# Attention scores from two float32r parts, two heads stacked in the array's 64-row halves

### What is the reference?

```python
x = x + 0.5 * lora_ffn(layernorm(x))
x = x + sparse_linear(layernorm(x))
x = x + 0.5 * lora_ffn(layernorm(x))
x = x + 0.5 * binary_ffn(layernorm(x))
x = x + attention(layernorm(x))
x = x + 0.5 * binary_ffn(layernorm(x))

def attention(x):                     # b=2, s=1024, H=32, HD=16
    q = rotary((x @ wq).reshape(b, s, H, HD))
    k = rotary((x @ wk).reshape(b, s, H, HD))
    v = (x @ wv).reshape(b, s, H, HD)
    scores = einsum('bqhd,bkhd->bhqk', q, k) / sqrt(HD)
    scores = where(tril, scores, finfo.min)
    probs = softmax(scores)
    return einsum('bhqk,bkhd->bqhd', probs, v).reshape(b, s, 512) @ wo
```

### What was edited?

- The parts of q and k are two, in float32r (the high one rounded, the low one the rest), in place of three in bfloat16. The cast to the middle part and GpSimd's subtraction for the low one are gone. The scratch in device memory is float32.
- Three products of parts are taken (high by high, low by high or high by low), so a head needs 48 contraction rows and not 96, and two more for the negated maximum and not three. Two heads stand in one tile, in rows 0 to 63 and 64 to 127, and their matmuls are issued one after the other into two PSUM banks.
- The causal part is added by matmuls of 64 columns in both directions; VectorE no longer adds a mask to the maximum scores. One `tensor_reduce` takes the maximum of two heads, over two banks. The ring has two such pairs of banks and not three single ones.
- The steps with keys on the partitions run over the first half of the queries and then the second; `o_bank` is one bank and not two, and `probs` has four smaller buffers. The value matmuls of a step come one step later, those of the last step in the next group.
- The negated maxima are split on GpSimd (two operations) and not on VectorE. All of `k_rows` is filled with ones by VectorE before the first load.
- The costs by which `woven` orders the work are changed with it.

```diff
-        parts = [sb(f"parts{p}", [P, 2, 3, TOK], BF16) for p in range(2)]
+        parts = [sb(f"parts{p}", [P, 2, 2, TOK], F32R) for p in range(2)]
...
-            def high_and_middle(N, n):
+            def high_part(N, n):
 
                 p = n % 2
                 act.wait_ge(rotated, N + (START + 1))
                 act.wait_ge(stored[p], (N - n) * (STORES // 2) + (n // 2 * STORES + START))
                 nc.scalar.copy(parts[p][:, :, 0, :], prod[p][:, 0:2, :]).then_inc(high, 1)
...
-                act.wait_ge(rest, N + (START + 1))
-                nc.scalar.copy(parts[p][:, :, 1, :], prod[p][:, 2:4, :]).then_inc(middle, 1)
...
-            def low_part(N, n):
-
-                p = n % 2
-                pool.wait_ge(middle, N + (START + 1))
-                nc.gpsimd.tensor_tensor(parts[p][:, :, 2, :], prod[p][:, 2:4, :], parts[p][:, :, 1, :], ALU.subtract).then_inc(low, 1)
...
-                nc.vector.tensor_tensor(prod[p][:, 2:4, :], prod[p][:, 0:2, :], parts[p][:, :, 0, :], ALU.subtract).then_inc(rest, 1)
+                nc.vector.tensor_tensor(parts[p][:, :, 1, :], prod[p][:, 0:2, :], parts[p][:, :, 0, :].bitcast(F32), ALU.subtract).then_inc(rest, 1)
...
-ROWS = 6 * HD
+ROWS = 3 * HD
 NEG = -3.0e38
+SIDE = P // 2
...
-    NBANK = 3
+    NSCORE = 3
+    NRING = 2
+    NPROB = 4
...
-        q_rows = [sb(f"q_rows{i}", [P, GH, S], BF16) for i in range(NBUF)]
-        k_rows = [sb(f"k_rows{i}", [P, GH, S], BF16) for i in range(NBUF)]
+        q_rows = [sb(f"q_rows{i}", [P, GH // 2, S], F32R) for i in range(NBUF)]
+        k_rows = [sb(f"k_rows{i}", [P, GH // 2, S], F32R) for i in range(NBUF)]
         v_rows = [sb(f"v_rows{i}", [P, QT, GH, 32]) for i in range(NBUF)]
-        probs = [sb(f"probs{i}", [P, GH, S]) for i in range(2)]
+        probs = [sb(f"probs{i}", [P, GH, D]) for i in range(NPROB)]
...
-        scores = [ctx.enter_context(nc.psum_tensor(f"att_scores{i}", [P, D], F32)) for i in range(NBANK)]
-        ring = [ctx.enter_context(nc.psum_tensor(f"att_ring{i}", [P, D], F32)) for i in range(NBANK)]
-        o_bank = [ctx.enter_context(nc.psum_tensor(f"att_o{i}", [P, D], F32)) for i in range(2)]
+        triangle = sb("triangle", [P, 4, P], BF16)
+        scores = [ctx.enter_context(nc.psum_tensor(f"att_scores{i}", [P, D], F32)) for i in range(NSCORE)]
+        o_bank = ctx.enter_context(nc.psum_tensor("att_o", [P, D], F32))
+        ring = [ctx.enter_context(nc.psum_tensor(f"att_ring{i}", [P, 2, D], F32)) for i in range(NRING)]
...
-        UNITS = [(h, i, half) for h in range(GH) for i in range(QT) for half in range(1 + (i >= QT // 2))]
+        UNITS = [(hp, i, half) for hp in range(2) for i in range(QT) for half in range(1 + (i >= QT // 2))]
...
-        KEYED = [(j, h, half) for j in range(QT) for h in range(GH) for half in range(j // (QT // 2), 2)]
-        NK = len(KEYED)
+        STEPS = [(half, j) for half in range(2) for j in range(QT // 2 * (half + 1))]
...
-            rows, parts = {"q": (q_rows, (0, 1, 2, 0, 1, 0)), "k": (k_rows, (0, 0, 0, 1, 1, 2))}[which]
-            for r, part in enumerate(parts):
-                src = g.scratch[which][part, bass.ds(head, GH * HD), bass.ds(tok, S)]
-                eng.dma_start(rows[buf][r * HD:(r + 1) * HD, :, :], src.rearrange("(h r) t -> r h t", h=GH)).then_inc(rows_loaded[buf], 16)
-
-
-        wo = probs[1][:, 0:KC, 0:D]
+            rows, parts = {"q": (q_rows, (0, 0, 1)), "k": (k_rows, (0, 1, 0))}[which]
+            for s in range(2):
+                for r, part in enumerate(parts):
+                    src = g.scratch[which][part, bass.ds(head + s * 2 * HD, 2 * HD), bass.ds(tok, S)]
+                    at = s * SIDE + r * HD
+                    eng.dma_start(rows[buf][at:at + HD, :, :].bitcast(F32), src.rearrange("(h r) t -> r h t", h=2)).then_inc(rows_loaded[buf], 16)
...
-                sp.dma_start(q_rows[buf][ROWS:ROWS + 3, :, :].rearrange("c h (i t) -> c (h i) t", t=P), neg_turned[:]).then_inc(max_loaded[buf], 16)
+                for s in range(2):
+                    at = s * SIDE + ROWS
+                    sp.dma_start(q_rows[buf][at:at + 2, :, :].bitcast(F32).rearrange("c h (i t) -> c (h i) t", t=P),
+                                 neg_turned[s * 4 * QT:(s + 1) * 4 * QT, :].bitcast(F32)).then_inc(max_loaded[buf], 16)
...
-                h, i, half = u
+                hp, i, half = u
                 w = keys(i, half)
-                at_least(pe, ring_done, base + n - NBANK + 1)
-                nc.tensor.matmul(bank[:, 0:w], q_rows[buf][0:ROWS, h, i * P:(i + 1) * P],
-                                 k_rows[buf][0:ROWS, h, half * D:half * D + w], start=True, stop=True).then_inc(ring_ready, 1)
+                diagonal = (i * P) // D == half
+                at_least(pe, ring_done, base + n - NRING + 1)
+                for s in range(2):
+                    at = s * SIDE
+                    last = nc.tensor.matmul(bank[:, s, 0:w], q_rows[buf][at:at + ROWS, hp, i * P:(i + 1) * P],
+                                            k_rows[buf][at:at + ROWS, hp, half * D:half * D + w], start=True, stop=not diagonal)
+                if diagonal:
+                    for c in range(2):
+                        for s in range(2):
+                            lo = w - P + c * SIDE
+                            last = nc.tensor.matmul(bank[:, s, lo:lo + SIDE], triangle[side(s), c, :], ident_b[side(s), side(s)],
+                                                    start=False, stop=c == 1)
+                last.then_inc(ring_ready, 1)
 
             def turn_max(base, n, bank, count):
                 pe.wait_ge(neg_ready, count)
-                at_least(pe, ring_done, base + n - NBANK + 1)
-                out = bank[0:3 * GH * QT, 0:P // 2].bitcast(BF16)
-                nc.tensor.transpose(out, neg_parts[:].rearrange("p c n -> p (c n)"), ident_b[:]).then_inc(ring_ready, 1)
-
-            def turn_o(base, n, bank, half, G1):
-
-                pe.wait_ge(o_copied, G1 * 2 + half + 1)
-                at_least(pe, ring_done, base + n - NBANK + 1)
-                for i in range(QT // 2):
-                    c = (half * (QT // 2) + i) * P
-                    last = nc.tensor.transpose(bank[:, i * P:(i + 1) * P], o_t[:, c:c + P], g.ident[:])
+                at_least(pe, ring_done, base + n - NRING + 1)
+                nc.tensor.transpose(bank[:, 0, 0:P], neg_parts[:].bitcast(F32), g.ident[:]).then_inc(ring_ready, 1)
+
+            def turn_o(base, n, bank, G1):
+
+                pe.wait_ge(o_copied, G1 * 2 + 2)
+                at_least(pe, ring_done, base + n - NRING + 1)
+                for i in range(QT):
+                    half, c = divmod(i, QT // 2)
+                    last = nc.tensor.transpose(bank[:, half, c * P:(c + 1) * P], o_t[:, i * P:(i + 1) * P], g.ident[:])
                 last.then_inc(ring_ready, 1)
...
-            def score(G, buf, n):
-
-                j, h, half = KEYED[n]
-                a, z = queries(j, half)
-                bank = scores[n % NBANK]
-                at_least(pe, exped, G * NK + n - NBANK + 1)
-                last = nc.tensor.matmul(bank[:, 0:z - a], k_rows[buf][0:ROWS + 3, h, j * P:(j + 1) * P],
-                                        q_rows[buf][0:ROWS + 3, h, a:z], start=True, stop=a != j * P)
-                if a == j * P:
-
-                    last = nc.tensor.matmul(bank[:, 0:P], causal[:], ident_b[:], start=False, stop=True)
-                last.then_inc(scored, 1)
-
-            def value(G, buf, j, half):
-
-                pe.wait_ge(exped, G * NK + keyed_until(j))
+            def score(G, buf, t, hp):
+
+                half, j = STEPS[t]
+                a, z = queries(half, j)
+                diagonal = a == j * P
+                banks = [scores[(t * GH + hp * 2 + s) % NSCORE] for s in range(2)]
+                for s in range(2):
+                    at = s * SIDE
+                    at_least(pe, exped, G * NK + (t * GH + hp * 2 + s) - NSCORE + 1)
+                    last = nc.tensor.matmul(banks[s][:, 0:z - a], k_rows[buf][at:at + ROWS + 2, hp, j * P:(j + 1) * P],
+                                            q_rows[buf][at:at + ROWS + 2, hp, a:z], start=True, stop=not diagonal)
+                    if not diagonal:
+                        last.then_inc(scored, 1)
+                if diagonal:
+                    for c in range(2):
+                        for s in range(2):
+                            last = nc.tensor.matmul(banks[s][:, c * SIDE:(c + 1) * SIDE], triangle[side(s), 2 + c, :], ident_b[side(s), side(s)],
+                                                    start=False, stop=c == 1)
+                            if c == 1:
+                                last.then_inc(scored, 1)
+
+            def value(G, buf, t):
+
+                half, j = STEPS[t]
+                pe.wait_ge(exped, G * NK + (t + 1) * GH)
+                if t == 0:
+                    pe.wait_ge(v_ready, G + 1)
                 if j == 0:
```

(144 more changed lines are left out.)

156 lines of the change are left out of this document (73 added, 83 removed).

### What does the profiler show before the change?

How to read it: one execution, slowest core, us unless ns; L and a number is a source line. 1 busy time by engine, 2 the same in 40 slices (tenths; PEclk the granted TensorE clock), 3 DMA queues, 4 the chain that set the end, 5 groups by cost and what they waited for, 6 DMA issues and landing times. The chain is left out here.

```text
span 1211.5 us, 23591 instructions
## 1 busy us (share of the span) xinstructions
PE 1069.3 (88%) x6366; PEld 658.3 (54%) x6366; DVE 882.1 (73%) x2494; ACT 507.0 (42%) x1090; POOL 259.4 (21%) x352
## 2 busy tenths in 40 slices
PE   1788898888989999817999989989998999998998
PEld 1667676766767878602334434434443444436887
DVE  2888888889765666627888868878886888813575
ACT  1322213222112333301647656656665666683111
POOL 1233378333113666641000000000000000000021
PEclk7699999999998999955979989999998999999999
DMA  9400000000010232365233433321343334000012
GB/s 278 146 0 0 1 1 0 1 0 1 1 35 26 80 103 79 92 126 81 28 51 54 54 57 43 49 51 25 54 55 55 55 55 54 2 2 1 0 47 93
DMA packets 46053, 58.64 MB, mean 48 GB/s; under 512 B 12136, under 2 KB 24808, under 8 KB 45936
## 3 DMA queue, kind: packets, MB, share of 16 engines
q1 hardware_dynamic: 39360, 55.27, 22.3%
q10 hardware_dynamic: 6576, 1.99, 1.2%
HBM read 40.07 MB, written 16.78 MB: 47 GB/s over the span
## 5 line engine op out<-in xcount | busy, mean ns | idle before, releaser
L1201 ACT ACTIVATE att_probs<-att_scores 128x512 f32<-128x512 f32 (+3 forms) x768 | 328.5, 494 | 189.6 <-PE att_scores L1133 170.0
L1257 DVE CUSTOM_DVE_ANT_0 att_ring<-att_ring,att_behind 128x128 f32<-128x128 f32 (+3 forms) x512 | 248.5, 501 | 71.1 <-PE att_ring L1105 63.8
L1105 PE MATMUL att_ring<-att_k_rows,att_q_rows 96*128 96x512 bf16 (+3 forms) x768 | 236.0, 351 | 40.6 <-DMA att_k_rows<-k_parts 31.6
L1129 PE MATMUL att_scores<-att_q_rows,att_k_rows 99*128 99x512 bf16 (+3 forms) x768 | 230.9, 338 | 21.9 <-issue 11.9
L1261 DVE TENSOR_REDUCE att_part_max<-att_ring 128x1 f32<-128x512 f32 x256 | 175.9, 687 | 9.0 <-PE att_ring L1105 8.4
L1105 PEld LDWEIGHTS att_ring<-att_k_rows,att_q_rows 96*128 96x128 bf16 x768 | 67.0, 99 | 206.8 <-DVE att_part_max L1257 91.5
L1144 PE MATMUL att_o<-att_probs,att_v_rows 128*32 128x512 f32 (+3 forms) x1536 | 160.4, 497 | 0.0
L1129 PEld LDWEIGHTS att_scores<-att_q_rows,att_k_rows 99*128 99x128 bf16 x768 | 74.8, 99 | 86.2 <-ACT att_probs L1201 41.5
L1226 POOL COPY att_v_rows<-v_then_o 128x512 f32 (+1 forms) x16 | 9.8, 614 | 484.2 <-PE att_o L1144 484.1
L1133 PE MATMUL att_scores<-att_ident_b,att_causal 128*128 128x128 bf16 x512 | 109.7, 223 | 0.0
L371 PE MATMUL ffn_y_bank<-w_hi,ffn_xt_lo 128*128 128x512 f32 x192 | 80.3, 418 | 0.7 <-DVE x L547 0.4
(11 more groups left out here) (166 smaller groups left out, 1934.4 us busy)
## 6 DMA issues: line engine op xcount, KB each, us to landing
att_q_rows<-q_parts SPq DMA_DIRECT2D x96, 128.0 KB, 4.2
att_k_rows<-k_parts SPq DMA_DIRECT2D x90, 128.0 KB, 7.0
q_parts<-qkv_parts SPq DMA_DIRECT2D x48, 128.0 KB, 2.3
k_parts<-qkv_parts SPq DMA_DIRECT2D x48, 128.0 KB, 2.3
x<-in_L_attn_data SPq DMA_DIRECT2D x4, 1024.0 KB, 11.0
out<-x SPq DMA_DIRECT2D x16, 256.0 KB, 2.0
v_then_o<-in_L_ffn_W_base SPq DMA_DIRECT2D x1, 1024.0 KB, 6.6
mask_in<-in_L_attn_mask SPq DMA_DIRECT2D x1, 1024.0 KB, 9.2
```

Source lines behind the costliest of these rows:

```text
L1105: nc.tensor.matmul(bank[:, 0:w], q_rows[buf][0:ROWS, h, i * P:(i + 1) * P], k_rows[buf][0:ROWS, h, half * D:half * D + w], start=True, sto ...
L1129: last = nc.tensor.matmul(bank[:, 0:z - a], k_rows[buf][0:ROWS + 3, h, j * P:(j + 1) * P], q_rows[buf][0:ROWS + 3, h, a:z], start=True, st ...
L1201: nc.scalar.activation(probs[j % 2][:, h, a:z], scores[n % NBANK][:, 0:z - a], ACT.Exp, scale=float(HD) ** -0.5).then_inc(exped, 1)
L1257: nc.vector.tensor_tensor_reduce(out=bank[:, 0:w], in0=bank[:, 0:w], in1=behind[:, D - w:D], scale=1.0, scalar=NEG, op0=ALU.add, op1=ALU.m ...
```

### What were the times without the change?

| | before |
|---|---|
| time, median of 3 runs | 1210.85 us (1210.39 to 1211.91) |
| span of the profiled execution (the only time that its page gives) | 1211.5 us |
| TensorE (PE) busy | 1069.3 us, 88% |
| TensorE weight loads (PEld) | 658.3 us, 54% |
| VectorE (DVE) busy | 882.1 us, 73% |
| ScalarE (ACT) busy | 507.0 us, 42% |
| GpSimd (POOL) busy | 259.4 us, 21% |
| mean granted TensorE clock | 0.938 of full speed |

### What happened to the run time?

Run time went up by 17.7%.

| | before | after |
|---|---|---|
| time, median | 1211.38 us (1210.39 to 1214.30, 4 runs) | 1430.86 us (1418.49 to 1465.67, 4 runs) |
| ratio, 95% interval | | 1.177 (1.170 to 1.184) |
| span of the profiled execution | 1211.5 us | 1422.0 us |
| mean granted TensorE clock | 0.938 | 0.782 |
| TensorE busy | 1069.3 us | 1263.6 us |

The account below looks back on a forecast made before the run. TensorE's attention rounds of 33 us were to fall until VectorE bound them at 25 us, 27 with waits: 15 rounds x 6 us save 90 us, the projection's end about 3, giving 1118 us, range 1080 to 1165.

Parts of the forecast that it names:

- TensorE sets the pace before: Attention of the kernel before: TensorE is busy 379 of 400 us, 31.3 us of work in a 33 us round.
- Half of the score matmuls' time goes, if pairs overlap as the value matmuls do: Attention, TensorE: half of 114.9 + 122.7 goes, 119 of 415 us or 29%, leaving about 22 us a round.
- On the other side: TensorE, less busy, is granted half its clock for long stretches, and the kernel ends near 1235 us: Attention: TensorE holds its 31 us plus added short matmuls; kernel near 1235 us; chance of slower 0.11.
- the sum that gave 1118 us: Whole kernel: 15 attention rounds save 6 us each, 90 us, and the projection's end about 3 us.
- the two halves running one after the other: Attention, score matmuls: 64-row halves do not overlap, TensorE holds its 31 us, kernel near 1235 us; chance of slower 0.11.
- VectorE then sets the pace, with 25 us a round: Attention: VectorE's 19.4 us for columns, some 4 fixed, 1.5 for copies and negation exceed TensorE's 22 us.
- 27 us a round at an undisturbed clock: Attention: VectorE's 25 us plus in-order waits on two ring buffers, estimated at 27 us a round, from 33.

### Why was the prediction wrong?

The main cause of the 219 us is float32r in the score matmuls. With the parts of q and k, the scratch and the turned maxima back in bfloat16, and all else of the change kept (the stacking too; the scores are less exact), the kernel took 1217.24 us in place of 1430.86.

Most of it comes through TensorE's clock. Between 640 and 1200 us the clock granted to the changed kernel is 0.66, with long stretches at 1.2 GHz; before it was 0.97. Adding one more bfloat16 matmul of 512 columns on 64 rows before each pair of exponential scores, 384 in all, brought the clock to 0.96 and the kernel down to 1289.64 us. So at least 141 us, two thirds of the loss, are the clock: 45.6 us a round became 37.7 with more to do. The changed kernel's own trace says the same. Between 570 and 1240 us it has 201 us of stretches at full clock and 469 at half. By the columns of maxima and of exponentials worked off in them, a round lasts 32.8 or 37.5 us at full clock and 53.6 or 51.9 at half, so at least 8 of the 12.6 us that a round lost are the clock's.

So two steps of the forecast failed. It halved the time of the score matmuls, where float32r pairs save a fifth; and it left TensorE's clock where it was, with no term for it in the sum, where it fell to 0.66. The second is the larger.

Point by point:

- **TensorE sets the pace before.** Right, and after as well: it is recorded busy 530 of 560 us of the attention.
- **Half of the score matmuls' time goes, if pairs overlap as the value matmuls do.** This step failed in its size. A float32r pair of 512 columns takes 0.35 us at full clock, where two bfloat16 matmuls took 0.44: a fifth is saved, not a half. The halves do run together: the two matmuls of a float32r pair start 3 ns apart (median of 102 pairs at full clock), and with bfloat16 parts the same pair takes 0.23 us. In float32r a weight load takes 185 ns and not 92, and the pair 0.12 us longer. The longer time goes with the load. Of the 267 float32r matmuls of 512 columns at full clock from 640 to 1200 us, 241 had their load begin less than 0.1 us before them, and these last 0.47 to 0.50 us in the median; the 25 whose load began over 0.2 us before them last 0.39, as long as in bfloat16. The prediction took durations from bfloat16 rows and gave float32r the same. On weight loads, the Trainium skill ("TensorE: Matmul & The Clock Gate", section "Weight-path perf modes") says that the fast load is only for types other than FP32. It does not name float32r; if that counts as FP32 there, the 185 against 92 ns agree with it.
- **On the other side: TensorE, less busy, is granted half its clock for long stretches, and the kernel ends near 1235 us.** This is the other step that failed, and the larger: the sum that gave 1118 us holds nothing for the clock, which was named only here, with a chance of 0.11 for slower. The level came, the reason did not. In 1064 to 1094 us the clock is 0.50 while TensorE is busy 29.53 of 30 us and waits 0.5. The price was too low as well: with half the clock over two thirds of the attention a round is 45.6 us, not the 33 plus short matmuls that it was priced at. The other way that was named with it, the two halves running one after the other, did not come.
- **VectorE then sets the pace, with 25 us a round.** Its terms held (the maximum of two heads takes 1224 ns for 1024 columns, by the predicted slope and fixed part 1240), but it never came to bind: it is busy 293 of 560 us.
- **27 us a round at an undisturbed clock.** Not reached by any run. If each added matmul of the 64-row filling cost the 0.22 us that a matmul of 512 columns took before, the changed kernel at a clock of 0.96 would take about 37.7 - 24 x 0.22 = 32.4 us a round, an estimate, against 33.0. It costs less where it can be seen: from the causal piece before a pair of 512 columns to the instruction behind the pair pass 0.45 us with the filling and 0.35 without (medians at full clock), and with 0.1 us each the estimate is 35.3. With the 32.8 to 37.5 counted above, float32r leaves hardly a gain even at full clock, and perhaps a loss. With bfloat16 parts the round is 33.4 us at a clock of 0.89 (29 to 31 in its stretches at full clock, counted by columns in the same way), and TensorE waits 27.3 us in 400 for exponentials and 15.8 for maxima; there the gain of the stacking went into waits and into stretches at half clock.

What is shown and what is not: that float32r in the stacked scores brings the half clock, and that the clock carries most of the loss, is shown. Which property of TensorE's stream the clock answers to is not. Neither the 64 rows (the filling on 64 rows restores it) nor waiting (0.5 us in 30) nor the type by itself explains it: in the two runs with every score matmul in float32r over all 128 rows, which mix the scores of two heads and leave out the subtraction of the maximum, the clock was 0.96 and 0.99, and the float32r projection before the attention runs at 1.00 (395 to 505 us).

### What carries over to other kernels?

Before two matmuls are stacked in the array's halves, look at the weight loads of that very type, how long they are and when they begin. Here both matmuls of a pair started together in either type, but with a float32r load that began with its matmul the pair took 0.12 us more, over half of the 0.21 us that stacking saved in bfloat16. Read the granted clock of the stretch beside the busy share: a TensorE that is recorded busy all the time can be at half its clock, and a change to its matmuls can lose more there than it saves. If the clock is in doubt, a few added matmuls that only fill are a cheap test: here the kernel got 141 us faster with more work.

### What did the runs show of the hardware that was not expected?

- Added work made the kernel faster: 384 matmuls of 512 columns took it from 1430.86 to 1289.64 us, by a clock of 0.96 in place of 0.64 (640 to 1100 us).
- Changes between 64-row and 128-row matmuls are dear. The same filling on 128 rows in place of 64 cost 61 us more (42.1 against 37.7 us a round); a float32r pair started 0.32 us behind it, and the filling 0.17 us after the first of four 64-row pieces, where a 64-row filling started after 0.07. Not all of the 61 us need be the change of rows, since the narrow filling also leaves the other half of the array to the pair. The starts without filling are cleaner: a 64-row piece started 0.33 us after a float32r matmul of 512 columns on 128 rows, a 128-row piece after 0.24. With only the causal part on 128 rows among 64-row pairs, the kernel took 1596.09 us, at a clock of 0.57. The Trainium skill ("TensorEngine Tiling (Array Packing)", section "Key Properties") says that changing the tiling mode drains TensorE; these starts agree with it.
- The float32r weight load stretches with the clock as matmuls do: 185 ns at full clock, 305 ns at half.
- When a float32r load begins matters as much as its length: at full clock, with all score matmuls on 128 rows, a matmul of 512 columns lasted 0.50 us where its load began with it and 0.40 where it had begun over 0.2 us before.
